# Scatters moved between stages of a graph-layer kernel: GpSimd alone on the scatter, gates added later, norms on VectorE, biases by matmul

## The diff under test

GpSimd no longer does arithmetic beside the first dense layer and the projection. The two gates of a node are stored side by side (512 columns instead of 256) and added in the attribute sums' stage, by one more GpSimd operation for each window. In the projection the scale and shift of the batch norm go to VectorE, and the biases of q, k and v, split on one partition into three bfloat16 parts, are added by a matmul with three rows in front of each product; ScalarE now copies the products out. The octs beside the three stages are 18, 12 and 16 instead of 12, 12 and 6, so 55 instead of 71 are left for the weighted sums. The interval of 12 steps there and the six slots are the same.

```diff
-HALF_MLP = 12
-MLP_OCTS = 2 * HALF_MLP
-PROJECT_OCTS = MLP_OCTS + (NW - 1) // OCT
+FIRST_OCTS = 18
+SECOND_OCTS = 12
+MLP_OCTS = FIRST_OCTS + SECOND_OCTS
+GATE_SETS = 4
+THIRD_OCTS = 16
+PROJECT_OCTS = MLP_OCTS + THIRD_OCTS
+KV_SETS = 4
...
# gin_mlp, first dense layer
                 def send(w, slot, nodes):
-                    sp.wait_ge(s_both, w + 1)
-                    sp.dma_start(k.node_gates[bass.ds(w * P, P), :], both[:, slot, :]).then_inc(s_sent[slot], 16)
+                    at = w % GATE_SETS
+                    sp.wait_ge(s_gate, w + 1)
+                    sp.dma_start(k.node_gates[w * P:(w + 1) * P, :], gates[:, 2 * at:2 * at + 2, :].rearrange(
+                        "p n d -> p (n d)")).then_inc(s_sent[at], 16)
...
-                    if w % 4 == 0 and w < 4 * HALF_MLP:
-                        load_oct(sp, k, w // 4 + 1)
+                    if w == 0 or (w < NW - 1 and 3 * w // OCT != (3 * w - 3) // OCT):
+                        load_oct(sp, k, 3 * w // OCT + 1)
...
             @block.gpsimd
             def _(pool):
-                def add_gates(w, slot, nodes):
...
-                over_windows(pool, (add_gates, 0), (spread, 0))
+                for g in range(FIRST_OCTS):
+                    spread_oct(pool, k, g)
...
-                over_windows(act, (gate, 2), (copy_turned, 0), (keep, 2))
+                over_windows(act, (keep, 2), (copy_turned, 0), (gate, 2))
...
# gin_close_and_project
         @block.sync
         def _(sp):
+            for n, name in enumerate(("L1_gnn_bq", "L1_gnn_bk", "L1_gnn_bv")):
+                sp.dma_start(bias[:, n * D:(n + 1) * D], a[name]).then_inc(s_b, 16)
...
+            sp.wait_ge(s_split, 6)
+            for n in range(3):
+                sp.dma_start(three[n:n + 1, :], parts[:, n, :]).then_inc(s_three, 16)
...
-                if w % OCT == 0 and 0 < w < NW - 1:
-                    load_oct(sp, k, MLP_OCTS + 1 + w // OCT)
+                if w % 3 == 1 and 4 <= w < NW - 1:
+                    load_oct(sp, k, MLP_OCTS + 1 + w // 3)
...
+            def widen(w, slot, nodes):
+
+                dve.wait_ge(s_new, w + 1)
+                dve.tensor_tensor(part[:, slot, :], k.acc[:, sum_window(w)], k.norm2[:, 0:D], ALU.mult).then_inc(s_part, 1)
+
+            def shift(w, slot, nodes):
+
+                here = part[:, slot, :]
+                dve.wait_ge(s_part, w * 2 + 1)
+                dve.tensor_tensor(here, here, k.norm2[:, D:2 * D], ALU.add).then_inc(s_part, 1)
...
-            over_windows(dve, (scale, 2), (residual, 1), (bias_q, 5), (measure, 1), (bias_kv, 5))
+            over_windows(dve, (scale, 2), (residual, 1), (widen, 0), (measure, 1), (shift, 0))
 
         @block.gpsimd
         def _(pool):
-            def norm(w, slot, nodes):
...
-            over_windows(pool, (norm, 0), (spread, 0))
+            for g in range(MLP_OCTS, PROJECT_OCTS):
+                spread_oct(pool, k, g)
...
+                pe.matmul(qps[slot][:, 0:D], ones, three[:, 0:D], start=True, stop=False)
                 for c in range(2):
-                    pe.matmul(qps[slot][:, 0:D], turned[:, slot, c * P:(c + 1) * P], wq[:, c, :], start=(c == 0),
+                    pe.matmul(qps[slot][:, 0:D], turned[:, slot, c * P:(c + 1) * P], wq[:, c, :], start=False,
                               stop=(c == 1))
+                pe.matmul(kps[slot][:, :], ones, three[:, D:], start=True, stop=False)
...
-            over_windows(act, (keep, 3), (root, 1))
+            def keep_q(w, slot, nodes):
+
+                act.wait_ge(s_qkv, w + 3)
+                act.copy(k.side[:, node_window(w)], qps[slot][:, 0:D])
+
+            def keep_kv(w, slot, nodes):
+
+                if w >= KV_SETS:
+                    act.wait_ge(s_out[w % KV_SETS], 16 * (w // KV_SETS))
+                act.copy(kv[:, w % KV_SETS, :], kps[slot][:, :]).then_inc(s_kv, 1)
+
+            over_windows(act, (keep, 3), (keep_q, 5), (keep_kv, 5), (root, 1))
...
# attend_first, beside the attribute sums
         def add_gates(w):
-            here = k.acc[:, sum_window(w)]
+            here, both = k.acc[:, sum_window(w)], gates[:, w % SETS, 0, :]
+            pool.wait_ge(s_gate[w % SETS], 16 * (w // SETS + 1))
+            pool.tensor_tensor(both, both, gates[:, w % SETS, 1, :], ALU.add).then_inc(s_both, 1)
+            pool.wait_ge(s_both, w + 1)
             pool.wait_ge(s_z[w % SETS], 16 * (w // SETS + 1))
-            pool.wait_ge(s_gate[w % SETS], 16 * (w // SETS + 1))
-            pool.tensor_tensor(here, here, gates[:, w % SETS, :], ALU.add).then_inc(s_summed, 1)
+            pool.tensor_tensor(here, here, both, ALU.add).then_inc(s_summed, 1)
```

More of the change, by code:

```diff
@@ L701, in gin_mlp @@
         nodes_in = room.take([P, 2, NW])
-        gates = room.take([P, 4, D])
-        both = room.take([P, 2, D])
+        gates = room.take([P, 2 * GATE_SETS, D])
         zps = [psum(nc, ctx, f"gin_z{i}", [P, 512]) for i in range(2)]
@@ L714, in gin_mlp @@
             nc, k, *(f"ginb_{n}" for n in ("w", "act1", "x", "u", "usum", "usq", "tot", "row", "bc", "all", "tick")))
-        s_line, s_gate, s_both, s_lines, s_cols = sems(nc, k, *(f"ng_{n}" for n in ("line", "gate", "both", "lines", "cols")))
-        s_sent = sems(nc, k, "ng_sent0", "ng_sent1")
+        s_line, s_gate, s_lines, s_cols = sems(nc, k, *(f"ng_{n}" for n in ("line", "gate", "lines", "cols")))
+        s_sent = sems(nc, k, *(f"ng_sent{n}" for n in range(GATE_SETS)))
         with nc.Block() as block:
@@ L731, in send @@
                 def send(w, slot, nodes):
-                    sp.wait_ge(s_both, w + 1)
-                    sp.dma_start(k.node_gates[bass.ds(w * P, P), :], both[:, slot, :]).then_inc(s_sent[slot], 16)
+                    at = w % GATE_SETS
+                    sp.wait_ge(s_gate, w + 1)
+                    sp.dma_start(k.node_gates[w * P:(w + 1) * P, :], gates[:, 2 * at:2 * at + 2, :].rearrange(
+                        "p n d -> p (n d)")).then_inc(s_sent[at], 16)
                 def stage(w, slot, nodes):
-                    if w % 4 == 0 and w < 4 * HALF_MLP:
-                        load_oct(sp, k, w // 4 + 1)
+                    if w == 0 or (w < NW - 1 and 3 * w // OCT != (3 * w - 3) // OCT):
+                        load_oct(sp, k, 3 * w // OCT + 1)
                 over_windows(sp, (send, 0), (stage, 0))
-                sp.wait_ge(s_sent[0], 16 * (NW + 1) // 2)
-                sp.wait_ge(s_sent[1], 16 * (NW // 2))
+                for n in range(GATE_SETS):
+                    sp.wait_ge(s_sent[n], 16 * len(range(n, NW, GATE_SETS)))
             @block.gpsimd
             def _(pool):
-                def add_gates(w, slot, nodes):
[L748 to L757, removed]
-                over_windows(pool, (add_gates, 0), (spread, 0))
+                for g in range(FIRST_OCTS):
+                    spread_oct(pool, k, g)
             @block.vector
@@ L786, in line @@
                         dve.wait_ge(s_lines, 16 * 6)
-                    if not early(w, 2):
-                        dve.wait_ge(s_both, w - 1)
+                    at = w % GATE_SETS
+                    if w >= GATE_SETS:
+                        dve.wait_ge(s_sent[at], 16 * (w // GATE_SETS))
                     for n in range(2):
-                        dve.scalar_tensor_tensor(out=gates[:, slot * 2 + n, :], in0=lines[:, 2 * n, :],
+                        dve.scalar_tensor_tensor(out=gates[:, at * 2 + n, :], in0=lines[:, 2 * n, :],
                                                  scalar=nodes_in[:, n, bass.ds(w, 1)], in1=lines[:, 2 * n + 1, :],
@@ L840, in gate @@
                     act.wait_ge(s_line, w * 2 + 2)
-                    act.activation(gates[:, slot * 2:slot * 2 + 2, :], gates[:, slot * 2:slot * 2 + 2, :],
-                                   ACT.Sigmoid).then_inc(s_gate, 1)
+                    here = gates[:, w % GATE_SETS * 2:w % GATE_SETS * 2 + 2, :]
+                    act.activation(here, here, ACT.Sigmoid).then_inc(s_gate, 1)
                 def copy_turned(w, slot, nodes):
@@ L877, in _ @@
                 sp.dma_start(bt2[:, :], a["L0_gnn_bt2"]).then_inc(s_w2, 16)
-                for q in range(HALF_MLP + 1, MLP_OCTS + 2):
+                for q in range(FIRST_OCTS + 1, MLP_OCTS + 2):
                     load_oct(sp, k, q)
@@ L884, in spread @@
                 def spread(w, slot, nodes):
-                    if w < 4 * HALF_MLP:
+                    if w < 4 * SECOND_OCTS:
                         pool.wait_ge(s_act1, w + 1)
-                        spread_part(pool, k, HALF_MLP + w // 4, w % 4 * 2, 2)
+                        spread_part(pool, k, FIRST_OCTS + w // 4, w % 4 * 2, 2)
                 over_windows(pool, (spread, 0))
@@ L989, in gin_close_and_project @@
         wkv = room.take([P, 2, 2 * D])
-        bias = room.take([P, 3 * D])
+        three = room.take([3, 3 * D], BF16)
+        ones = room.take([3, P], BF16)
+        scratch = Arena(room.region[0:1, room.at:])
```

(60 more changed lines are left out.)

## The program it belongs to

```python
# layer 0 (GIN), after agg = segment_sum(h[src], dst)
z = (1.0 + eps_gin) * h + agg
t = jax.nn.relu(_batchnorm(jnp.dot(z, W1) + b1, g1, bt1))
out = jax.nn.relu(_batchnorm(jnp.dot(t, W2) + b2 + h, g2, bt2))
x = _layernorm(x + out)
# layer 1: projections, then scores, softmax and weighted sums over the edges
q, k, v = x @ Wq.T + bq, x @ Wk.T + bk, x @ Wv.T + bv
...
# layer 2: two gates of each node and a sum over its outgoing edges
edge_proj = edge_attr @ W_sum + b_sum
sum3d = jax.ops.segment_sum(edge_proj, src, num_segments=num_nodes)
cent_term = jax.nn.sigmoid(centralities @ W_cent + b_cent)
vor_term = jax.nn.sigmoid(voronoi_values @ W_vor + b_vor)
out = x + z_in[in_deg] + z_out[out_deg] + cent_term + vor_term + sum3d
```

## Where the time went without the edit

| what | us |
|---|---|
| median of three runs | 6577.95 |
| the profiled execution's own time | 6579.89 |
| its span | 6577.8 |
| PE, DVE, ACT, POOL busy in the span | 5229.8, 3156.9, 575.3, 4774.3 |
| projection: first GpSimd operation after the barrier, first residual on VectorE, first transpose on TensorE | 1488.50, 1495.26, 1497.55 |
| first gather of the edge scores | 1649.6 |
| weighted sums: first and last scatter start | 2873.9, 3703.9 |

### One profiled run, no edit

How to read it: one execution, slowest core, us unless ns; L and a number is a source line. 1 busy time by engine, 2 the same in 40 slices (tenths; PEclk the granted TensorE clock), 3 DMA queues, 4 the chain that set the end, 5 groups by cost and what they waited for, 6 DMA issues and landing times. The chain is left out here.

```text
span 6577.8 us, 81481 instructions
## 1 busy us (share of the span) xinstructions
PE 5229.8 (80%) x17709; PEld 2987.2 (45%) x17709; DVE 3156.9 (48%) x6909; ACT 575.3 (9%) x1543; POOL 4774.3 (73%) x4827
## 2 busy tenths in 40 slices
PE   6778888668777887646666787789999998999887
PEld 3444443555333333334444576444444444444443
DVE  2223555568677777764444698411111133333327
ACT  0000000452000000010000002200000000000014
POOL 5777777777777777787777534777777777777765
PEclk8677888989777667668788899865556699999968
DMA  5454445333999999847677776433333344444455
GB/s 149 153 153 154 151 151 158 124 96 123 300 316 315 313 318 316 267 141 226 221 231 226 209 216 180 131 104 105 104 105 106 109 134 134 134 134 133 134 115 191
DMA packets 693302, 1164.31 MB, mean 177 GB/s; under 512 B 104143, under 2 KB 490427, under 8 KB 692756
## 3 DMA queue, kind: packets, MB, share of 16 engines
q0 software_dynamic: 224288, 633.55, 32.2%
q1 hardware_dynamic: 468486, 525.34, 25.1%
q10 hardware_dynamic: 110, 0.23, 0.0%
HBM read 870.96 MB, written 287.77 MB: 176 GB/s over the span
## 5 line engine op out<-in xcount | busy, mean ns | idle before, releaser
L2245 PE MATMUL l_sums<-big 128*128 (+1 forms) x3520 | 1591.5, 544 | 184.7 <-DMA big<-x_rows,place_tab 100.9
L196 DVE TENSOR_TENSOR big<-iota_row,dst_tab 128x512 f32<-128x512 f32 x660 | 458.3, 695 | 1666.5 <-PE l_sums L2245 853.6
L2202 POOL DMA_INDIRECT big<-x_rows,place_tab x880 | 867.0, 985 | 268.1 <-issue 241.0
L1168 POOL DMA_INDIRECT big<-kv_rows,idx_tab x880 | 831.9, 945 | 283.0 <-issue 231.8
L579 POOL DMA_INDIRECT big<-in_x,big x832 | 831.7, 1000 | 269.6 <-issue 243.4
L2202 POOL DMA_INDIRECT big<-x_rows,idx_tab x832 | 801.5, 963 | 261.3 <-issue 251.0
L1222 PE MATMUL es_q<-big 128*128 x1760 | 772.0, 572 | 179.8 <-DVE big L1241 176.3
L2245 PEld LDWEIGHTS l_sums<-big 128*128 128x128 f32 x3520 | 719.8, 244 | 342.3 <-issue 312.1
L613 PE MATMUL l_sums<-big 128*128 x1760 | 710.4, 528 | 205.5 <-SPq L138 156.2
L1535 PE MATMUL ws_sums<-big 128*128 128x264 f32 x1760 | 547.9, 477 | 269.7 <-DVE big L1555 267.9
L1222 PEld LDWEIGHTS es_q<-big 128*128 128x128 f32 x1760 | 396.5, 265 | 504.8 <-issue 478.8
(11 more groups left out here) (300 smaller groups left out, 5604.2 us busy)
## 6 DMA issues: line engine op xcount, KB each, us to landing
v_edge<-big SPq DMA_DIRECT2D x880, 128.0 KB, 4.2
big<-v_edge SPq DMA_DIRECT2D x220, 512.0 KB, 6.7
bin_rows<-big SPq DMA_DIRECT2D x110, 520.0 KB
sims<-bin_rows SPq DMA_DIRECT2D x110, 520.0 KB, 4.2
staging<-in_edges SPq DMA_DIRECT2D x57, 520.0 KB, 4.4
gate_rows<-big SPq DMA_DIRECT2D x49, 512.0 KB, 3.2
big<-gate_rows SPq DMA_DIRECT2D x49, 512.0 KB, 3.5
big<-in_edges SPq DMA_DIRECT2D x47, 520.0 KB, 4.4
```

Source lines behind the costliest of these rows:

```text
L196: return dve.tensor_tensor(out, rows, columns.unsqueeze(2).to_broadcast([P, QUAD, P]), ALU.is_equal)
L1168: pool.indirect_dma_start(ring[:, u, :], None, k.kv_rows, bass.IndirectOffsetOnAxis(ap=k.idx[:, s:s + 1], axis=0)).then_inc(s_row[u], 16)
L2202: pool.indirect_dma_start(ring[:, u, :], None, k.x3_rows, bass.IndirectOffsetOnAxis(ap=column, axis=0)).then_inc(s_row[u], 16)
L2245: pe.matmul(sums[:, bank_of(node[u] + turn, D)], onehot[:, u % HALF, :], flat[:, bass.ds(at, D)], start=False, stop=True, skip_group_check ...
```

## Expected

The prediction took GpSimd's unbroken scatters, 830 us, to bound the weighted sums, where any gain would lie. It summed 6578 - 65 + 3 + 19 = 6535 us, range 6510 to 6565, with 0.86 for faster by over 0.2%.

## Timing with the edit

New time over old: 0.9941, so faster.

The changed kernel takes 6541.55 us (median of four runs, 6536.69 to 6546.37) where the kernel before took 6581.09 us on the same chip (6577.58 to 6584.69): a ratio of 0.9941, 95% interval 0.9929 to 0.9954. That is 39 us less, and the prediction was 43 us less. The sum came out nearly right, but four of its terms were off, one of them in favour of the change and three against it, and they cancelled.

The account below looks back on a forecast made before the run.

Parts of the forecast that it names:

- four of its terms: Whole kernel: weighted sums 65 us less, first dense layer +3, projection +19, attribute sums' additions in GpSimd's idle time.
- The mechanism in the weighted sums: Weighted sums: octs waiting for GpSimd pace the steps; 588 steps in 573 us, then 292 free, 761 us against 826.
- the time of a free step: Weighted sums, after the last oct's load: 0.66 us or a little less a step, 188 us for 292 steps.
- the 96 steps in 100 us: Weighted sums before the change: measured steps said to agree with 12 steps an oct of 11.7 us, 0.97 us each.
- The step that failed in the projection: Projection: bias matmuls add 768 columns, 0.35 us a window, 17 us over 49; splitting the biases 2 more; +19 us.
- a TensorE without slack: Projection before the change: TensorE busy all of the time, 171 matmuls in 50 us, ten a window, 2.93 us a window.
- 163 to 186 forecast: Projection: 128 scatters at 1.27 to 1.45 us take 163 to 186 us, ending about as late as the stage.
- The first dense layer: First dense layer: 144 scatters make 180 to 190 us where the stretch lasted about 180; +3 us taken.
- The added gates: Attribute sums: the additional GpSimd additions fall into its idle time, so nothing was added to the sum.

## Looking back

### Why the prediction was right on the time, and wrong on the size of its terms

What the change did, in the main: it cut the weighted sums, whose pace GpSimd's scatters set, from 852 to 757 us by moving 16 of the 71 octs there (128 of 568 scatters) to earlier stages. It paid 15 us in the first dense layer, 40 in the projection and about 6 in the attribute sums. The prediction had 65 us less there and 3, 19 and 0 more. That these came to 43 us less, where 39 were measured, is luck: the gain was taken 31 us too small and the costs 40 us too small.

**The mechanism in the weighted sums was right.** The prediction said that SyncE's loads of octs wait for GpSimd and hold up the loads of edge values behind them, so that 12 steps go for each oct of 11.7 us, and that 49 instead of 65 paced octs leave 292 steps to run freely. The changed trace has the turn at the predicted place: 575 us after the first scatter (573 forecast) the last paced load goes out, and the steps go from 0.98 to 0.55 us. The proof is one number: with 17 steps for an oct instead of 12, and the same scatters and transfers, the steps fell from 0.98 to 0.70 us each, the stage from 757 to 666 us and the kernel to a ratio of 0.9811 to the one before. The Trainium skill says on "DMA: Bandwidth & Descriptors", in "Anatomy of one DMA — SWDGE (gpsimd) path", that DMA engines don't wait on semaphores and that every wait is taken on the issuing sequencer before dispatch. By that rule a load behind a waiting one can't go out, whatever is free, and the trace agrees for SyncE: three loads of edge values go out within 2.5 us of each load of an oct, and then none for 9 us.

**Its size was too small: 65 us were forecast, 96 measured. The term that was mis-sized is the time of a free step.** The prediction took 0.64 us for it, from a slice of the trace before (3625 to 3675 us, 75 steps in 50 us) that it called free. But the last paced load goes out at 3635.4 us, so the first part of that slice is still paced. From 3645 us on, before the change, 97.5 steps took 53 us, 0.54 us each; after it 102.5 steps took 56 us beside scatters and 155 steps 84 us behind the last one, 0.55 and 0.54 us. So neither scatters nor a fuller DMA (0.90 against 0.79 of the time) slowed the free steps. Each oct that no longer paces gives back 12 x (0.98 - 0.54) = 5.2 us, and 16 of them 84 us; the steps took 82 us less (first to last matmul 817.2 us before, 735.4 after). The other 14 us are the end of the stage. Before, the last scatter was issued 6 us behind the last matmul, and the next stage's first matmul came 28.1 us behind that last matmul; now scatters have long landed and it comes 14.2 us behind. The forecast looked at the end of the steps alone. A smaller slip did no harm: the 96 steps in 100 us that it took to agree with 0.97 us are 1.04 us each, but over 600 us they average 0.975.

**The step that failed in the projection: the bias matmuls were priced by their columns.** The prediction took 768 columns a window, 0.35 us, and 19 us for the stage; the stage grew by 40. Measured, a window takes 3.72 us with the bias matmuls, 3.41 with two of 8 columns each and 2.80 with none. So they cost 0.92 us a window: 0.31 for the columns and 0.61 for being there. The Trainium skill, on "TensorE: Matmul & The Clock Gate" in "Back-to-back issue gap", gives 262 cycles for 256 columns and 518 for 512 for the isolated spacing of a matmul; by an estimate from it that would be 0.33 us for the two at 2.4 GHz. The trace agrees for the columns and not for the rest: the fp32 transposes and products around the bfloat16 matmuls got 0.39 us longer, which that rule doesn't have. What in TensorE takes this time no run here shows; the weight loads of the small matmuls and the change of type were not tried apart.

**TensorE was not the only limit, before or after.** The prediction read 50.00 busy us in 50 as a TensorE without slack at 2.93 us a window. In the changed stage without bias matmuls a window takes 2.80 us, at the same granted clock of 1.00. Before, VectorE and GpSimd were full too (46.74 and 45.56 of 50 us), and TensorE's product for q, which needs VectorE's addition of the biases of k and v, started 0.11 us behind that addition window after window (1562.99 against 1562.22 + 0.66). These rows are of the kernel before:

```profile
1562.22 0.66 DVE L1064 TENSOR_TENSOR sims<-qkv_k,sims 128x512 f32<-128x512 f32 x1
1562.99 0.73 PEld L1108 LDWEIGHTS qkv_q<-sims 128*128 128x128 f32 x4
```

So TensorE did wait, for VectorE. Whether VectorE's own work or GpSimd's beside it had set that pace is not shown, since the change relieved both; together the relief was worth 0.13 us a window, and the bias matmuls took 0.92. The scatters are the second limit after the change: with the bias matmuls taken out the stage still took 186 us, and 184.5 with those of 8 columns, against 161 before. In both, the 128 scatters were issued over 180 to 182 us (163 to 186 forecast), and the stage closed 4.5 us behind them. So the scatters alone would have made the stage some 24 us longer than before, and the bias matmuls take it from there to 202.

**The first dense layer: 3 us were forecast, 15 measured, and the question was put wrongly.** The scatters were sized well (144 in 189 us, forecast 180 to 190), but the 3 us went by the low end of that forecast and by about 180 us for the old stretch, which was 178. More weighs what the prediction never asked: how long the stage would be if GpSimd did less. Before, its addition and two scatters came every 3.53 us, 173 us for 49 windows, so GpSimd set the length. With the 12 octs of before and without GpSimd's additions it took 130 us, 47 less than before. (The order of ScalarE's steps and the stores of the gates changed together with the additions and were not tried apart.) The change spent all of it on six more octs: GpSimd is full again, and VectorE waits 45 us for stores of gates that stand in SyncE's queue behind loads of octs. These cost 63 us there (193.3 against 130.1 us), just their 48 scatters at 1.3 us, and brought 25 in the weighted sums (781.8 against 756.7); taken back, the kernel ran at a ratio of 0.9898 instead of 0.9941. The ten octs beside the projection were nearly free: 200.8 us with 6, 201.7 with 16. They had room because the bias matmuls made that stage long; with these left out, 16 octs held it at 186 us.

**How it adds up.** With the rewritten stages and the octs of before, the kernel ran at 0.9991 (0.9981 to 1.0), so the rewriting alone won next to nothing: in the profiled execution 47 us were won in the first dense layer and 40 lost in the projection. Moving the octs brings the rest, 0.9991 to 0.9941, some 33 us in the timed runs; the profiled executions differ by 21, and the one with the octs of before was the quickest of its ten, 16 us under their median. Its weighted sums were 12 us shorter than before at the same 568 scatters, which took 22 ns less each on average (1.137 against 1.159 us); why is not shown, and the changed kernel, at 1.157 us, doesn't have it.

**The added gates were not quite free.** The prediction put GpSimd's 49 additions into idle time. The attribute sums took 337 us before and 342 to 350 in all six changed kernels, with 223 instead of 208 GB/s moved. Whether it is the wider gates or the additions was not tried; it is 6 us. The close of layer 2 behind it took 107 us before and 108 to 112 in the six, which nothing here explains.

### What to carry to other kernels

Background work on a helper engine is free in a stage only up to the length that the other engines set there: find that length with less of it first (130 us here with 96 scatters, room for some 100 of 1.3 us), and fill each stage no further. Where one queue issues two streams and one of them waits, the ratio between the two is a pacing constant; whenever the amount of background work changes, it has to be set anew (12 to 17 steps was worth more than twice the change itself). A rate is read from a stretch that lies wholly behind the turn: a slice that straddled it gave 0.66 us a step where 0.54 was true. A small matmul put between large ones should be priced by measuring it at 8 columns, not by its columns.

### What the runs showed of the hardware that was not expected

- A three-row bfloat16 matmul of 8 columns between fp32 matmuls takes 0.11 us itself, and two of them in a window make the fp32 work around them 0.39 us longer (2.80 to 3.19 us of it), at a granted clock of 1.00. Its weight load takes 90 ns, against 192 ns for a 128x128 fp32 one.
- TensorE shown busy in 50.00 of 50 us ran the same work in 4% less time (2.80 against 2.93 us a window) when GpSimd's additions were gone and VectorE's additions of biases were gone with them. The ends of matmuls are modelled, and short waits hide in them.
- VectorE's scaling of a window (128x256 fp32) took 886 ns on average while GpSimd's additions ran beside it, and 419 ns in the kernel without these additions and without bias matmuls:

```profile
L1052 DVE TENSOR_SCALAR sims<-sims 128x256 f32<-128x256 f32 x49 | 43.4, 886 | 1.9 <-DVE sims L1048 0.2
```

```profile
L1075 DVE TENSOR_SCALAR sims<-sims 128x256 f32<-128x256 f32 x49 | 20.5, 419 | 1.8
```

- A scatter of 128 rows costs GpSimd 1.26 us when nothing disturbs it (0.96 and a gap of 0.30), and 1.44 to 1.48 us on average beside the weighted sums, whether the steps there go at 0.98 or at 0.70 us.
